# A transformer layer with sixteen experts: which sum in DRAM begins as what

### What does this kernel compute?

```python
x  = x + attention(layernorm(x))          # 16 heads of 16, rope, causal mask
xt = layernorm(x).reshape(-1, 256)        # the x of this line is called x1 in the kernel
scores = softmax(xt @ Wg.T)               # 16 experts, best 2 of 4 groups, best 4 experts
h = silu(xt @ W1[e].T) * (xt @ W3[e].T)   # for each chosen expert e, 176 wide
y = sum over the chosen e of scores[e] * (h @ W2[e].T)
z = (silu(xt @ Ws1.T) * (xt @ Ws3.T)) @ Ws2.T   # the shared expert, 352 wide
out = x + y + z
```

### Which lines change?

The first sum begins as x1, stored by the sync queue behind the x1 sum of `mix`. The second begins as z, copied out of PSUM by ScalarE (two copies of 128x256 for each batch, at the steps where VectorE had its additions) and stored where the old store stood. Only the third is cleared, in eleven pieces of three tiles of 128 rows (384 KB); two more pieces of one tile clear the spare rows behind the first two sums. Before, there were ten pieces of six tiles (768 KB), two of three and one of one. VectorE's two additions for each batch are gone. The x1 sum of a batch now waits for ScalarE's norm of two batches before and for the store of x1, where it waited for the additions.

```diff
-ZEROS = [(0, T, 1)] + [(i, n * P, TPB * 3) for i in range(1, NACC) for n in range(0, T // P - TPB, TPB * 3)]
-ZEROS += [(i, T - TPB * P, TPB + 1) for i in range(1, NACC)]
+X1_SUM, Z_SUM = 0, 1
+ZEROS = [(X1_SUM, T, 1), (Z_SUM, T, 1)]
+ZEROS += [(i, n * P, 3) for i in range(Z_SUM + 1, NACC) for n in range(0, T // P + 1, 3)]
...
# sync queue
+            def rows_of_batch(i, b):
+                return acc_scr[i][b * S:(b + 1) * S].rearrange("(i p) d -> p i d", p=P)
+
+            def mix(b, k):
+                if k != 14:
+                    return
+                w.wait_ge(s_x1, b + 1)
+                w.wait_ge(d_resid, 16 * b)
+                e.dma_start(rows_of_batch(X1_SUM, b), x1[b % 2][:]).then_inc(d_resid, 16)
+
             def shared(b, k):
                 if k != 16:
                     return
-                w.wait_ge(s_base[0], b + 1)
-                w.wait_ge(s_base[1], b + 1)
-                e.dma_start(acc_scr[0][b * S:(b + 1) * S].rearrange("(i p) d -> p i d", p=P), base[b % 2][:]
-                            ).then_inc(d_base[b % 2], 16)
+                w.wait_ge(s_z[0], b + 1)
+                w.wait_ge(s_z[1], b + 1)
+                e.dma_start(rows_of_batch(Z_SUM, b), z[b % 2][:]).then_inc(d_z[b % 2], 16)
...
# ScalarE
+            def copy_z(b, i):
+                w.wait_ge(s_shared[i], b + 1)
+                w.wait_ge(d_z[b % 2], 16 * (b // 2))
+                e.activation(z[b % 2][:, i, :], of_bank("shared", b, f"y{i}")[:, 0:D], ACT.Copy).then_inc(s_z[i])
...
+                elif k == 15:
+                    copy_z(b, 1)
...
+                elif k == 12:
+                    copy_z(b, 0)
...
# VectorE
                 elif k == 11:
                     w.wait_ge(s_wo, b + 1)
-                    w.wait_ge(s_base[0], b - 1)
-                    w.wait_ge(s_base[1], b - 1)
+                    w.wait_ge(s_norm[1], 2 * (b - 2) + 2)
+                    w.wait_ge(d_resid, 16 * (b - 1))
                     e.tensor_tensor(x1[b % 2][:].rearrange("p i d -> p (i d)"),
...
-            def add_base(b, i):
-                w.wait_ge(s_shared[i], b + 1)
-                w.wait_ge(d_base[b % 2], 16 * (b // 2))
-                e.tensor_tensor(base[b % 2][:, i, :], of_bank("shared", b, f"y{i}")[:, 0:D], x1[b % 2][:, i, :],
-                                ALU.add).then_inc(s_base[i])
...
-                elif k == 15:
-                    add_base(b, 1)
...
-                elif k == 12:
-                    add_base(b, 0)
```

More of the change, by code:

```diff
@@ L303, in layer_kernel @@
         xn2 = [sb1(f"xn2_{i}", [P, TPB, ROW], F32) for i in range(NXN)]
-        base = [sb1(f"base{i}", [P, TPB, D], F32) for i in range(2)]
+        z = [sb1(f"z{i}", [P, TPB, D], F32) for i in range(2)]
         lg = [sb1(f"lg{i}", [P, TPB, E], F32) for i in range(2)]
@@ L358, in layer_kernel @@
         d_nmax = [sems(f"d_nmax{i}_", 2) for i in range(2)]
-        d_base = sems("d_base", 2)
+        d_resid, d_z = sem("d_resid"), sems("d_z", 2)
         d_rows = sems("d_rows", NXN)
@@ L377, in layer_kernel @@
                                     "x2T_hi", "x2T"))
-        s_gate_up, s_lg, s_tanh, s_gate, s_hid, s_hid_turned, s_hidT_hi, s_hidT, s_shared, s_base = (
+        s_gate_up, s_lg, s_tanh, s_gate, s_hid, s_hid_turned, s_hidT_hi, s_hidT, s_shared, s_z = (
             sems(f"s_{x}", 2) for x in ("gate_up", "lg", "tanh", "gate", "hid", "hid_turned", "hidT_hi", "hidT",
-                                        "shared", "base"))
+                                        "shared", "z"))
         s_route, s_lexp, s_token, s_ranked, s_chosen, s_chosen0 = (
@@ L384, in layer_kernel @@
         s_wexp_hi, s_wexp = sem("s_wexp_hi"), sem("s_wexp")
-        s_counts, s_tab, s_tab_pe = (sem(f"s_{x}") for x in ("counts", "tab", "tab_pe"))
+        s_tab, s_tab_pe = (sem(f"s_{x}") for x in ("tab", "tab_pe"))
         (s_xb_turned, s_xbT_hi, s_xbT, s_copied, s_hidden, s_silu, s_up, s_up_turned, s_upT_hi,
@@ L415, in given_back @@
                 if name[0] == "y":
-                    return s_base[i], b + 1
+                    return s_z[i], b + 1
                 return (s_hid if name[0] == "u" else s_hidT)[i], 2 * b + int(name[2]) + 1
@@ L443, in behind_all @@
             w.wait_ge(s_x2T, B)
+            w.wait_ge(d_resid, 16 * B)
             for i in range(2):
-                w.wait_ge(s_base[i], B)
-                w.wait_ge(d_base[i], 16 * (B // 2))
+                w.wait_ge(s_z[i], B)
+                w.wait_ge(d_z[i], 16 * (B // 2))
             for i in range(NXN):
@@ L650, in sync_program @@
                     maxima(b, k)
+                elif stage == "mix":
+                    mix(b, k)
                 elif stage == "shared":
@@ L1771, in gpsimd_program @@
                         w.wait_ge(d_zero, 16 * len(ZEROS))
+                        w.wait_ge(d_resid, 16 * (ORDER_AT + 1))
                         for i in range(2):
-                            w.wait_ge(d_base[i], 16 * len(range(i, ORDER_AT + 1, 2)))
+                            w.wait_ge(d_z[i], 16 * len(range(i, ORDER_AT + 1, 2)))
                     for _, j in parts_at(3, k):
```

### What did one profiled run look like?

How to read it: one execution, slowest core, us unless ns; L and a number is a source line. 1 busy time by engine, 2 the same in 40 slices (tenths; PEclk the granted TensorE clock), 3 DMA queues, 4 the chain that set the end, 5 groups by cost and what they waited for, 6 DMA issues and landing times.

```text
span 898.5 us, 21163 instructions
## 1 busy us (share of the span) xinstructions
PE 773.5 (86%) x6130; PEld 690.9 (77%) x6161; DVE 694.2 (77%) x2394; ACT 491.6 (55%) x1284; POOL 511.4 (57%) x489
## 2 busy tenths in 40 slices
PE   5789999989998999999989767799999999999700
PEld 4567887877877787778777556799999999999700
DVE  6667788978887788888776675688888888888525
ACT  6246555454555556454545443477777776666500
POOL 5133326555555655565655554677777788888800
PEclk9989999999999999999999988899999999999955
DMA  3956358547645764674351365899999888988699
GB/s 123 249 163 188 103 166 239 154 147 217 201 158 170 225 181 161 177 210 151 123 168 65 95 206 164 207 181 201 188 188 188 161 141 142 141 138 121 72 382 376
DMA packets 115744, 157.92 MB, mean 176 GB/s; under 512 B 13488, under 2 KB 100016, under 8 KB 115632
## 3 DMA queue, kind: packets, MB, share of 16 engines
q1 hardware_dynamic: 88032, 115.52, 43.5%
q0 software_dynamic: 26736, 36.85, 23.2%
q10 hardware_dynamic: 864, 4.19, 1.1%
HBM read 74.55 MB, written 81.43 MB: 174 GB/s over the span
## 4 chain that ended last, share of the span: by engine, by line
PE 51%; DVE 21%; issue 10%; DMA 5%; another core or an unknown queue 4%; POOL 4%; ACT 3%; SPq 1%; POOLq 0%; ACTq 0%; DVEq 0%
PE bank L708 25%; PE bank L989 9%; DVE row_max L1331 6%; PE bank L962 3%; PE bank L761 3%; DMA acc<-acc_scr 2%; PE bank L807 2%; PE bank L791 2%; DMA acc_scr<-yb,tokens 2%; DVE rope_b L1317 2%; PE bank L977 2%; POOL roped L1710 2%; PE bank L978 2%; DVE stats L1281 2%
## 5 line engine op out<-in xcount | busy, mean ns | idle before, releaser
L1743 POOL DMA_INDIRECT acc_scr<-yb,tokens x143 | 225.4, 1576 | 63.6 <-issue 28.2
L1732 POOL DMA_INDIRECT rows_scr<-xn,rows_of x128 | 125.0, 976 | 68.1 <-DVE rows_of L479 35.9
L708 PE MATMUL bank<-wexp,xbT_hi 128*128 (+1 forms) x572 | 151.0, 346 | 0.0
L1331 DVE TENSOR_REDUCE row_max<-bank 128x2 f32<-128x512 f32 (+1 forms) x192 | 127.9, 681 | 25.8 <-remote 17.8
L1097 ACT ACTIVATE probs<-bank 128x512 f32<-128x512 f32 x192 | 109.9, 605 | 42.5 <-PE bank L807 39.3
L989 PE MATMUL bank<-wexp,upT 112*128 (+3 forms) x572 | 121.4, 305 | 0.7 <-ACT yb L1209 0.7
L1717 POOL TENSOR_SCALAR_AFFINE_SELECT probs<-probs 128x1024 f32<-128x1024 f32 x64 | 70.4, 1100 | 78.5 <-ACT probs L1097 76.8
L761 PE MATMUL bank<-kst,qst 112*128 112x256 f32 (+1 forms) x512 | 96.1, 293 | 14.8 <-DVE row_max L1331 11.5
L761 PEld LDWEIGHTS bank<-kst,qst 112*128 112x128 f32 x512 | 78.0, 196 | 27.4 <-DVE row_max L1331 14.5
L708 PEld LDWEIGHTS bank<-wexp,xbT_hi 128*128 128x128 f32 x572 | 94.0, 192 | 0.0
L708 PE MATMUL bank<-wexp,xbT_lo 128*128 (+1 forms) x286 | 92.8, 325 | 0.0
(11 more groups left out here) (229 smaller groups left out, 2243.8 us busy)
## 6 DMA issues: line engine op xcount, KB each, us to landing
xb<-rows_scr SPq DMA_DIRECT2D x143, 138.0 KB
qk_scr<-ropeds_hi SPq DMA_DIRECT2D x64, 256.0 KB, 2.3
qst<-qk_scr SPq DMA_DIRECT2D x64, 192.0 KB
kst<-qk_scr SPq DMA_DIRECT2D x64, 192.0 KB
acc<-acc_scr SPq DMA_DIRECT2D x12, 768.0 KB, 14.8
qk_scr<-ropeds_lo SPq DMA_DIRECT2D x32, 256.0 KB, 2.6
acc_scr<-zero SPq DMA_DIRECT2D x10, 768.0 KB
st<-in_wexp SPq DMA_DIRECT2D x36, 152.0 KB
```

Source lines behind the costliest of these rows:

```text
L708: ins = e.matmul(region, stationary(s, k), moving(m, k), start=(j == 0), stop=(j == n - 1), skip_group_check=True)
L1331: e.tensor_reduce(row_max[:, half, h:h + n, i], view, AX.X, ALU.max).then_inc(s_max)
L1732: e.indirect_dma_start(rows_scr[:, :], bass.IndirectOffsetOnAxis(ap=rows_of[b % 2][:, i, r:r + 1].bitcast(U32), axis=0), x2[:, i, :], None ...
L1743: e.indirect_dma_start(acc_scr[j % NACC][:, :], bass.IndirectOffsetOnAxis(ap=tokens[j % NTOK][:].bitcast(U32), axis=0), yb[j % NYB][:], No ...
```

### How fast was the old version?

| what | value |
|---|---|
| time, median of three runs | 893.56 us |
| span of the profiled execution | 898.5 us |
| TensorE busy | 773.5 us (86%) |
| VectorE busy | 694.2 us (77%) |
| GpSimd busy | 511.4 us (57%) |
| ScalarE busy | 491.6 us (55%) |
| TensorE's share of the chain that ended last | 51% |
| VectorE's share of that chain | 21% |

### Did it help?

Change in run time: -0.47%.

The changed kernel takes 891.57 us (median of 20 runs, 887.31 to 896.22). The kernel before, run beside it, takes 895.09 us (20 runs, 891.05 to 903.34). The ratio is 0.9953, with a 95% interval of 0.9937 to 0.9968: faster by about 4.2 us by the ratio (3.5 by the medians), about half of the 8 us that were forecast.

A forecast was written before the change was run, and what follows sets the result against it. VectorE's full stretch, then a 2.2 us DMA-queue wait, were taken to set the 30.6 us attention period; 0.62 us per period over some 13 periods makes 8 us, 893.6 less 8 is 885.5 us, range 874 to 893 (8 in 10).

The forecast's parts named there:

- the 13 periods of the forecast: Attention pipeline from 120 to 540 us: some 13 periods, each 0.62 us shorter, were to make 8 us.
- VectorE's relief: Attention period, VectorE's full stretch: two additions off the chain at 0.31 us each were to give 0.62 us per period.
- The wait behind it: Behind VectorE's full stretch: a 2.2 us wait on a DMA queue, able to follow because the full stretch shortens by more.
- the 1.0 us of the clearing that was halved: Full stretch of transfers: clearing piece cut from 768 to 384 KB, about 1.0 us less of transfers at 382 GB/s.
- The copies on ScalarE: Attention period: two copies on ScalarE, measured by its 384 ns eviction, taken as free because ScalarE is often idle.
- The way to a slower kernel that the prediction named: ScalarE's copies hold back exponentials and rope copies: 0.4 us per period, 14 periods, 5.5 us, ending at 897; slower 0.12.
- The rest: Outside the attention pipeline: the expert part and the final sum were to keep their work.

### Why was the prediction half right?

**What the time did.** The change was forecast to give 8 us, from 893.6 to 885.5; it gave about 4.2 (ratio 0.9953, interval 0.9937 to 0.9968; by the medians, 895.09 and 891.57 us, 3.5). A period of the attention pipeline is read on VectorE: a full stretch of work, from the sum that forms x1 to the second `nmax` (the negated maxima of the scores); a wait, from there to the first row maximum behind `oTn_lo` (the low part of the attention's turned output); and the rest. The main cause is one: VectorE's two additions for each batch are gone, its full stretch is 0.54 us shorter (21.23 to 20.69), and the wait for TensorE's results right behind it is 0.26 us longer (5.46 to 5.72). Of the period of 30.61 us 0.32 go; times the 13 periods of the forecast that is 4.2 us, the gain by the ratio.

**VectorE's relief: right.** It was priced at 0.62 us in each period, two additions at the 0.31 us that each held of the chain. Measured, 0.54. With two instructions of the same length, whose results nothing reads, put on VectorE in place of the additions, the stretch was 21.17 us and the period 30.52. So 0.23 of the 0.32 us went back, with the new store of x1 and the smaller clears kept: it is this relief that makes most of the kernel's gain. By the trace, that is: the whole time of that run (ratio 0.9954, interval 0.9924 to 0.9983) is too uncertain to show 3 us.

**The wait behind it: wrong, and this is the step that failed.** The prediction took the last 2.2 us of this wait, which the chain labels "another core or an unknown queue", for a wait on a DMA queue, because the DMA engines were full while it lasted, and let it "follow because the full stretch shortens by more", by the 1.0 us of the clearing that was halved. So the sum gave nothing back behind the full stretch, where 0.26 us came back. The wait does not hang on transfers. In the changed kernel with the clearing pieces doubled the wait was 5.69 us and the period 30.27; with the clearing moved elsewhere 5.71, with the load of x moved too 5.85; with the scattered rows cut to a third of their bytes 5.73, though the DMA share in its last 1.76 us fell to between 0.12 and 0.77. VectorE waits there for TensorE: for the transposes of the attention's output (`o_sb`), over ScalarE's copy of them (`oTn_hi`), and for the scores whose maxima it forms. When ten matmuls for each batch were dropped from the kernel before, the wait shrank from 5.46 to 4.32 us, the period from 30.61 to 29.60, and the kernel gained 1.5% by the medians (881.05 against 894.8 us) and 1.8% by the ratio. What the operands of the waiting instruction are written by would have told it ahead; that two things happen at the same time does not.

The trace shows why the label misleads. TensorE and then ScalarE in the changed kernel's timeline:

```profile
299.19 0.60 PE L736 MATMUL bank<-ident,o_sb 128*128 128x128 f32 x4
...
300.26 0.39 PE L778 MATMUL bank<-mask_b,ident_b 128*128 128x512 bf16 x1
```

```profile
303.08 0.60 ACT L1122 ACTIVATE oTn_hi<-bank 128x512 fp32r<-128x512 f32 x1 [2.25 <-remote]
```

The transposes are recorded as done at 299.79 us, and the copy that needs them starts 3.3 us later; the record of their semaphore stands at 303.06. The row maximum that ends the wait is the same case: the last matmul of its scores (`mask_b`) is recorded as done at 300.66 us, the record of its semaphore stands at 304.51, and the maximum starts at 304.53. By the records no engine is at work on what the waiting engine needs, so the profile writes "remote" or "another core or an unknown queue". The Trainium skill, page "Perfetto Trace Analysis", section "Tensor Engine Instruction (MATMUL, LD_WEIGHTS)", says that the end of a matmul in the profile is estimated from the instruction's size, while the semaphore is updated once PSUM has acknowledged the bytes; the 3.3 us here agree that the recorded end is not the moment from which others can go on.

**The copies on ScalarE: nearly free, as said.** A copy takes 384 ns. With each made twice the median period was 30.39 us where it was 30.29, 0.10 us for 0.77 us of work. The way to a slower kernel that the prediction named, copies that hold back the exponentials by 0.4 us in each period, did not happen. The sum given for it does not close: 5.5 us on 893.6 are 899.1 and not 897, unless some 2 us of the gain are kept, which are not worked out.

**The rest.** The third stretch of the period is 3.87 us in both kernels. From GpSimd's first addition of an expert block to the end it is 336.1 us before and 335.4 after: the expert part and the final sum kept their work, as said.

**What stays open.** Two things. First, what holds TensorE's completions up in this stretch: as a rule their records stand 0.01 us behind the matmuls' ends, here up to 3.9 us, in bunches, and this with the DMA engines full or nearly idle. Full DMA engines alone do not do it: in the expert part of the changed kernel (650 to 850 us, DMA share 0.84) the latest of 256 such records stands 0.08 us behind. The row scatters that GpSimd issues in this stretch were the same in number in every run, so no run rules them out. Second, why the same relief of TensorE, ten matmuls for each batch, is worth 1.0 us of the period in the kernel before and 0.25 to 0.4 us in the changed one. A picture of two lists, VectorE's and TensorE's, of which the longer sets the period, does not give both numbers. That the wait ends with TensorE's results is shown; what sets their time is not.

### What carries over to other kernels?

Price the relief of an engine only up to its next wait in order, and find what ends that wait from what writes the waiting instruction's operands: a label "unknown", or a DMA engine that is full at the time, is no cause. Where run-to-run spread hides the effect, cut a steady period in the trace at fixed instructions and compare the stretches as medians: this showed 0.3 us in 30, where one run's whole time could not tell 3 us in 890. The periods of one trace differed by some 0.2 us, and no kernel here was traced twice, so a difference of 0.1 us is not shown by it. The spans of two traces can differ by more than the change itself (by 11.1 us here, for a gain of some 4), so look at the granted clock before comparing their spans.

### What did the runs show that was not expected?

- For about 4 us in each period the records of TensorE's completions come late and in bunches. In the changed kernel five of them stand between 304.51 and 304.73 us, for matmuls whose recorded ends are spread from 300.66 to 303.13.
- The engine that led the chain was not the one worth most: dropping ten matmuls for each batch from the kernel before, in whose pipeline VectorE's row maxima held the largest part of the chain, gave 13.8 us by the medians, nearly four times the 3.5 that the removal of VectorE's additions gave.
- Relief of VectorE arrives in part only: 0.32 of 0.83 us for the additions, 0.28 of 1.05 us for shorter row maxima.
